# Inner rows of a quantised feed-forward handled by pairs of chunks, rows of x half a tile ahead

## What was changed

The inner rows are quantised by pairs of chunks: tops, mask, scale, inverse, GpSimd's multiply, clamp and rescale each run once on 1,024 columns where they ran twice on 512. Products stay at 512 columns, but the two of a pair stand back to back at the head of each half tile. The clamp and rescale of a pair come after the two products of the next half tile. The quantisation of x starts half a tile earlier. TensorE's order and ScalarE's order are as they were; TensorE's transpose of a chunk now waits for the rescale of its whole pair.

```diff
@@ tiles
-            inner = sb("inner", [P, 2, 512], F32)
-            fine = sb("fine", [P, 3, 512], F32)
-            q8 = sb("q8", [P, 3, 512], F8)
+            NQ = NJ // 2
+            inner = sb("inner", [P, 2, 1024], F32)
...
+            class Place:
+                def __init__(self, name, cols, sems):
+                    self.fine, self.q8 = sb(name + "_fine", [P, cols], F32), sb(name + "_q8", [P, cols], F8)
...
+            pair_place = [Place(f"pair{u}", 1024, i_step) for u in range(2)]
+            x_place = Place("row", D, x_step)
@@ GpSimd
-                    for j in range(NJ):
-                        divide(inner[:, j % 2, :], j % 2, i_step, n * NJ + j)
-                        if j == 0 and after:
-                            divide(x_sb[:, 1 - u, :], 2, x_step, n + 1)
-                        if j == 1 and twice_before:
+                    for q in range(NQ):
+                        divide(inner[:, q, :], pair_place[q], n * NQ + q)
+                        if q == 0 and twice_before:
                             root(n - 2)
+                    if twice_after:
+                        divide(x_sb[:, u, :], x_place, n + 2)
@@ TensorE
                 def turn_i(n, j):
                     s = n * NJ + j
-                    pe.wait_ge(i_quant, s + 1)
+                    pe.wait_ge(i_quant, n * NQ + j // 2 + 1)
@@ VectorE
+                def rescale_pair(n, q):
+                    wait(dve, i_copied, n * NJ + 2 * q)
+                    dve.sem_inc(idle, 1)
+                    rescale(pair_place[q], n * NQ + q, iq[:, 2 * q:2 * q + 2, :].rearrange("p j i -> p (j i)"), i_quant)
...
+                def product(n, j):
+                    dve.wait_ge(gated, n * NJ + j + 1)
+                    nc.vector.tensor_tensor(inner[:, j // 2, j % 2 * 512:(j % 2 + 1) * 512], g_sb[:, j % 2, :], gu_ps[:, j % 2, 1, :],
+                                            ALU.mult).then_inc(inner_ready, 1)
...
+                    for q in range(NQ):
+                        at, s = pair_place[q], n * NQ + q
+                        product(n, 2 * q)
+                        product(n, 2 * q + 1)
+                        if q == 0:
+                            if after:
+                                clamp_x(n + 1)
+                            if twice_before:
+                                measure(n - 2)
+                            if before:
+                                clamp_pair(n - 1, NQ - 1)
+                            if after:
+                                rescale_x(n + 1)
+                            if before:
+                                rescale_pair(n - 1, NQ - 1)
+                        else:
+                            if twice_after:
+                                dve.wait_ge(x_in_sem[u], (i + 1) * 16 + 16)
+                                find_top(x_sb[:, u, :], x_place)
+                            if twice_before:
+                                normalise(n - 2)
+                            clamp_pair(n, 0)
+                            if twice_after:
+                                mask(x_place, n + 2)
+                            rescale_pair(n, 0)
+                        dve.wait_ge(inner_ready, n * NJ + 2 * q + 4)
+                        find_top(inner[:, q, :], at)
...
+                        mask(at, s)
...
+                        make_scale(at, s)
+                        if q == 1 and before:
                             add_residual(n - 1, i + u - 1, 1 - u)
...
+                        invert(at, s)
+                        if q == 1 and twice_after:
+                            invert(x_place, n + 2)
```

More of the change, by code:

```diff
@@ L2172, in mx_ffn, with blocks, wide @@
             g_sb = sb("g_sb", [P, 2, 512], F32)
-            inner = sb("inner", [P, 2, 512], F32)
-            fine = sb("fine", [P, 3, 512], F32)
-            q8 = sb("q8", [P, 3, 512], F8)
+            NQ = NJ // 2
+            inner = sb("inner", [P, 2, 1024], F32)
             iq = sb("iq", [P, NJ, 512], BF16)
             iqT = sb("iqT", [P, 2, KC, P], BF16)
-            top = sb("top", [P, 3, NB], F32)
-            scale = sb("scale", [P, 3, NB], F32)
-            inverse = sb("inverse", [P, 3, NB], F32)
+            class Place:
+                def __init__(self, name, cols, sems):
+                    self.fine, self.q8 = sb(name + "_fine", [P, cols], F32), sb(name + "_q8", [P, cols], F8)
+                    self.top, self.scale, self.inverse = [sb(f"{name}_{k}", [P, cols // MXB], F32) for k in ("top", "scale", "inverse")]
+                    self.sems = sems
+                def blocks(self, ap):
+                    return ap.rearrange("p (b e) -> p b e", e=MXB)
+                def wide(self, ap):
+                    return ap[:, :].rearrange("p (b o) -> p b o", o=1).to_broadcast([P, ap.shape[1], MXB])
             r_sb = sb("r_sb", [P, D], F32)
@@ L2251, in _, with divide, steps @@
             def _(pool):
[L2252 to L2259, removed]
-                    for j in range(NJ):
-                        divide(inner[:, j % 2, :], j % 2, i_step, n * NJ + j)
-                        if j == 0 and after:
-                            divide(x_sb[:, 1 - u, :], 2, x_step, n + 1)
-                        if j == 1 and twice_before:
+                def divide(src, at, s):
+                    pool.wait_ge(at.sems["inverted"], s + 1)
+                    nc.gpsimd.tensor_tensor(at.blocks(at.fine[:, :]), at.blocks(src), at.wide(at.inverse),
+                                            ALU.mult).then_inc(at.sems["divided"], 1)
+                def steps(n, u, twice_before=True, twice_after=True):
+                    for q in range(NQ):
+                        divide(inner[:, q, :], pair_place[q], n * NQ + q)
+                        if q == 0 and twice_before:
                             root(n - 2)
+                    if twice_after:
+                        divide(x_sb[:, u, :], x_place, n + 2)
                 def root(n):
@@ L2269, in root @@
                     nc.gpsimd.tensor_tensor(rstd[:, :], veps[:, :], c.half[:, 0:1], ALU.pow).then_inc(rstd_ready, 1)
-                divide(x_sb[:, 0, :], 2, x_step, 0)
+                divide(x_sb[:, 0, :], x_place, 0)
+                divide(x_sb[:, 1, :], x_place, 1)
                 steps(0, 0, twice_before=False)
@@ L2276, in _ @@
                     steps(i * 2 + 1, 1)
-                steps(N - 2, 0)
-                steps(N - 1, 1, after=False)
+                steps(N - 2, 0, twice_after=False)
+                steps(N - 1, 1, twice_after=False)
                 root(N - 2)
@@ L2396, in _ @@
                 dve.sem_inc(inner_ready, 2)
[L2400 to L2420, removed]
+                def find_top(src, at):
+                    nc.vector.tensor_reduce(at.top[:, :], at.blocks(src), AX_X, ALU.max,
+                                            apply_absolute_value=True).then_inc(at.sems["topped"], 1)
@@ new lines, in mask, with make_scale @@
+                def mask(at, s):
+                    dve.wait_ge(at.sems["topped"], s + 1)
+                    nc.vector.tensor_scalar(at.top[:, :].bitcast(I32), at.top[:, :].bitcast(I32), EXPONENT, None,
+                                            ALU.bitwise_and).then_inc(at.sems["masked"], 1)
+                def make_scale(at, s):
+                    dve.wait_ge(at.sems["masked"], s + 1)
+                    nc.vector.tensor_scalar(at.scale[:, :], at.top[:, :], TINY, 16.0, ALU.max, ALU.mult).then_inc(at.sems["scaled"], 1)
@@ L2421, in clamp, with invert @@
+                def invert(at, s):
+                    dve.wait_ge(at.sems["scaled"], s + 1)
+                    nc.vector.reciprocal(at.inverse[:, :], at.scale[:, :]).then_inc(at.sems["inverted"], 1)
+                def clamp(at, s):
+                    dve.wait_ge(at.sems["divided"], s + 1)
                     dve.sem_inc(idle, 1)
-                    nc.vector.tensor_scalar(q8[:, a, :], fine[:, a, :], 7.5 / 64, -7.5 / 64, ALU.min, ALU.max,
-                                            saturate=False).then_inc(sems["clamped"], 1)
@@ L2425, in rescale @@
-                def rescale(a, sems, s, dst, done):
-                    dve.wait_ge(sems["clamped"], s + 1)
+                    nc.vector.tensor_scalar(at.q8[:, :], at.fine[:, :], 7.5 / 64, -7.5 / 64, ALU.min, ALU.max,
+                                            saturate=False).then_inc(at.sems["clamped"], 1)
+                def rescale(at, s, dst, done):
+                    dve.wait_ge(at.sems["clamped"], s + 1)
                     dve.sem_inc(idle, 1)
-                    wide = scale[:, a, :].rearrange("p (b o) -> p b o", o=1).to_broadcast([P, NB, MXB])
-                    nc.vector.tensor_tensor(dst.rearrange("p (b e) -> p b e", e=MXB),
-                                            q8[:, a, :].rearrange("p (b e) -> p b e", e=MXB), wide, ALU.mult).then_inc(done, 1)
@@ L2432, in clamp_chunk, with clamp_pair @@
[L2432 to L2436, removed]
```

(45 more changed lines are left out.)

## What the kernel has to compute

```python
def _quantize_mx(x, ebits, mfrac, emax_elem, max_norm):
    xb = x.reshape(shp[:-1] + (shp[-1] // 32, 32))
    amax = jnp.max(jnp.abs(xb), axis=-1, keepdims=True)
    sexp = jnp.floor(jnp.log2(jnp.where(amax == 0, 1.0, amax))) - emax_elem
    scale = jnp.exp2(jnp.clip(sexp, -127.0, 127.0))
    return (_quantize_elem(xb / scale, ebits, mfrac, max_norm) * scale).reshape(shp)
...
def _mx_linear(x, w):
    return jnp.einsum('bsh,oh->bso', _q_act(x), _q_w(w))
gate = _mx_linear(x, w_gate)          # 512 -> 2048
up = _mx_linear(x, w_up)              # 512 -> 2048
inter = jax.nn.silu(gate) * up
ffn = _mx_linear(inter, w_down)       # 2048 -> 512, inter quantised again
x = _layernorm(x + ffn, axis=-1)
```

## Where the time went without the edit

| what | value |
|---|---|
| median of 3 executions | 2534.7 us (2532.56 to 2540.56) |
| the profiled execution's own time | 2535.12 us |
| its span | 2533.5 us |
| VectorE busy over the span | 1627.2 us (64%) |
| TensorE matmul busy over the span | 2050.9 us (81%) |
| gate and up, all of the stage (L2300) | 127.2 us busy, 24.9 us idle before, 23.7 of it until a product |
| GpSimd multiply by the inverse, 512 columns (L2256) | 1047 ns each |
| tops of 512 columns of x (L2401) | 680 ns each |
| normalised row of 512 columns (L2466) | 540 ns each |

### Its profile

The page is one execution under the profiler, slowest core; times in us unless marked ns, Lnnn a source line. Parts: engine busy times, 40 slices in busy tenths (PEclk is TensorE's granted clock), DMA queues, the critical chain, the costliest instruction groups (busy, mean ns, idle before and its releaser), DMA issues. The chain is left out here.

```text
span 2533.5 us, 45688 instructions
## 1 busy us (share of the span) xinstructions
PE 2050.9 (81%) x14866; PEld 1660.1 (66%) x14867; DVE 1627.2 (64%) x3404; ACT 830.8 (33%) x2423; POOL 1199.0 (47%) x1556
## 2 busy tenths in 40 slices
PE   6999967776799999789999148888669999757776
PEld 5777746776798999678888135656458777533332
DVE  4666637996877666644433547677446666548887
ACT  3444522210411111112112135454435555433332
POOL 2444437985455555443431625555325554413332
PEclk9999979995899999999999568889679999889998
DMA  4222326552633333343331630110031120041111
GB/s 150 76 91 109 117 103 149 130 112 81 212 118 113 106 99 104 130 137 128 126 126 66 235 133 25 34 50 25 35 133 35 50 66 17 34 133 38 46 50 42
DMA packets 116958, 238.37 MB, mean 94 GB/s; under 512 B 12576, under 2 KB 33696, under 8 KB 114816
## 3 DMA queue, kind: packets, MB, share of 16 engines
q1 hardware_dynamic: 97792, 180.56, 21.3%
q0 software_dynamic: 9856, 39.85, 4.8%
q10 hardware_dynamic: 9216, 16.78, 3.2%
HBM read 160.97 MB, written 76.19 MB: 94 GB/s over the span
## 5 line engine op out<-in xcount | busy, mean ns | idle before, releaser
L92 PE MATMUL moes_gu_ps<-moes_xT_hi,moes_wu_hi 128*128 128x256 f32 x704 | 202.9, 288 | 6.6 <-DVE moes_wd_lo L1767 6.6
L93 PE MATMUL moes_gu_ps<-moes_xT_lo,moes_wu_hi 128*128 128x256 f32 x704 | 202.5, 288 | 0.0
L94 PE MATMUL moes_gu_ps<-moes_xT_hi,moes_wu_lo 128*128 128x256 f32 x704 | 202.2, 287 | 0.0
L92 PE MATMUL moee_gu_ps<-moee_xT_hi,moee_w_hi 128*128 128x256 f32 x504 | 146.5, 291 | 28.3 <-issue 28.3
L448 POOL TENSOR_SCALAR cross_p_sb<-cross_p_sb,cross_rsum 128x256 f32<-128x256 f32 x256 | 117.6, 479 | 105.6 <-DVE cross_rsum L857 105.6
L448 POOL TENSOR_SCALAR mha_p_sb<-mha_p_sb,mha_rsum 128x128 f32<-128x128 f32 (+1 forms) x256 | 103.8, 426 | 123.2 <-DVE mha_rsum L857 123.2
L716 ACT ACTIVATE cross_p_sb<-cross_s_ps,cross_nmax 128x256 f32<-128x256 f32 x256 | 118.6, 490 | 132.3 <-DVE cross_nmax L851 132.3
L448 POOL TENSOR_SCALAR gqa_p_sb<-gqa_p_sb,gqa_rsum 128x128 f32<-128x128 f32 (+1 forms) x256 | 117.6, 459 | 73.8 <-DVE gqa_rsum L857 55.6
L2256 POOL TENSOR_TENSOR mxf_fine<-mxf_inner,mxf_inverse 128x512 f32<-128x512 f32 x64 | 67.0, 1047 | 174.8 <-DVE mxf_inverse L2417 174.8
L716 ACT ACTIVATE mha_p_sb<-mha_s_ps,mha_nmax 128x128 f32<-128x128 f32 (+1 forms) x256 | 105.0, 436 | 132.7 <-DVE mha_nmax L848 132.2
L716 ACT ACTIVATE gqa_p_sb<-gqa_s_ps,gqa_nmax 128x128 f32<-128x128 f32 (+1 forms) x256 | 105.0, 437 | 129.7 <-DVE gqa_nmax L848 129.7
(11 more groups left out here) (477 smaller groups left out, 6985.4 us busy)
## 6 DMA issues: line engine op xcount, KB each, us to landing
moee_wraw<-in_moe_experts POOLq DMA_DIRECT2D x24, 768.0 KB, 5.4
sorted_x<-mha_zeros SPq DMA_DIRECT2D x16, 1024.0 KB, 7.8
moes_mx_w<-in_mx_weights SPq DMA_DIRECT2D x48, 256.0 KB, 2.8
moee_x_sb<-sorted_x SPq DMA_DIRECT2D x22, 512.0 KB, 3.9
sorted_y<-moee_o_sb SPq DMA_DIRECT2D x21, 512.0 KB, 3.0
moes_stage<-in_moe_shared SPq DMA_DIRECT2D x11, 768.0 KB, 4.5
convb_strip_hi<-strips ACTq DMA_DIRECT2D x32, 256.0 KB, 3.6
convb_strip_lo<-strips ACTq DMA_DIRECT2D x32, 256.0 KB, 4.1
```

Of the source, the lines that this page charges most:

```text
L92: nc.tensor.matmul(out, lhs[0], rhs[0], start=first, stop=False)
L93: nc.tensor.matmul(out, lhs[0], rhs[1], start=False, stop=False)
L94: return nc.tensor.matmul(out, lhs[1], rhs[0], start=False, stop=last)
```

## Timing with the edit

New time over old: 1.0496, so slower.

The changed kernel takes 2662.1 us (median of four executions, 2657.47 to 2666.81) against 2536.0 us for the kernel before in the same comparison: ratio 1.0496, 95% interval 1.0468 to 1.0525. It is 126 us slower, outside the predicted range of 2592 to 2640 us.

The account below looks back on a forecast made before the run. The prediction took a loop through three engines as the bound: half tiles of 10.9 and 10.5 us, 21.4 us a tile against 16.1, so 5.3 us over some 15.5 tiles, 82 us more. It forecast 2616 us, range 2592 to 2640.

Parts of the forecast that it names:

- the loop: Closed circle through TensorE, ScalarE and VectorE in each half tile: 10.9 and 10.5 us, a tile 21.4 against 16.1.
- VectorE's other work: In the loop: x clamp 0.43 us, statistics 0.64, x rescale 0.68; in the other half tile, x tops, normalised row.
- GpSimd's multiply and the wide tops: GpSimd's pair, about 2.1 us, hidden; VectorE's tops and short operations, 2.3 us, fit behind TensorE's 6 us, save nothing.
- eight short VectorE operations: Taken out of each tile; with less clamp waiting, worth about 1.3 us a tile if VectorE set the pace.
- The step that failed: TensorE from a transpose to the silu behind the next gate and up: 3.06 us, twice 6.1 us.
- The other side: TensorE runs ahead, no product waits, VectorE alone sets the pace: 1.3 us less a tile, 2514 us; chance of faster 0.04.

## Looking back

### Why the prediction had the direction right and the size wrong

**The main cause.** TensorE works in a fixed order and needs a quantised pair before it may make the next gate and up. The change lets that pair come only after both products of the next half tile and VectorE's work between them and the clamp. So each half tile (two chunks) became one closed loop through TensorE, ScalarE and VectorE, and VectorE's wait for silus rose from 4.5 us in all to 165.0 us. With the transposes moved one place later in TensorE's program and all the wide operations kept, the kernel took 2558.9 us instead of 2662.1: 7.1 of the 8.0 us a tile that the change had cost were gone. Of these 8.0 us, 4.6 are the loop itself, and 3.4 come from TensorE's clock, which fell while TensorE waited in the loop.

**Right: the loop and that it makes the kernel slower.** The prediction named the chain (two rounds of TensorE, silu, product, VectorE's work up to the rescale) and made it 10.9 and 10.5 us a half tile, 21.4 us a tile. With TensorE kept busy by 36 transposes in each half tile whose results nobody reads, so that its clock stayed up (0.97), the tile took 20.65 us: the loop's terms were 0.75 us too large together. By an estimate from the profile, 0.6 us of that are the wide operations, which the prediction priced as two narrow ones: clamp and rescale of a pair took 0.68 + 1.22 = 1.90 us and not 2.22.

**Right: the place of VectorE's other work counts.** The prediction counted this work into the loop. Putting clamp, statistics and rescale of x and the tops and normalised row behind the pair's rescale, where TensorE works, took 2.6 us off each tile (2624.1 us in all) without removing one operation.

**Right: GpSimd's multiply and the wide tops are hidden.** Neither stands on the chain of the changed kernel, and VectorE's wait for GpSimd ahead of the clamp fell from 24.4 us in all to 0.4 us.

**A count that was off without harm.** The prediction took eight short VectorE operations out of each tile. The profile has 192 instructions fewer in 16 tiles, which is twelve a tile: two each of tops, mask, scale, inverse, clamp and rescale.

**Wrong: the pace of TensorE inside the loop.** The step that failed took transpose to silu as 3.06 us in both rounds, from a row of the kernel before, where TensorE hardly stood still: its longest wait for a quantised chunk or row was 2.4 us, and its granted clock from 2280 to 2500 us was 0.98. In the loop it stands idle 3.6 to 5.1 us in each half tile (4.2 or 4.7 in most). The granted clock then stood at 0.50 (1.2 GHz) when work came back: a gate and up took up to 3.62 us instead of 1.89, the four down matmuls 1.91 instead of 1.03. From the transpose to the end of the first gate and up one half tile took 2418.19 - 2412.47 = 5.7 us and the next 4.3 us, where the second round of the same half tile, at the high clock, took 3.1. The unread transposes measure the term: 24.1 us a tile without them, 20.65 with them, so 3.4 us a tile and 53 us of the kernel (2662.1 to 2609.1). The prediction had put this term at nothing. Without it the kernel came out at 2609 us, inside the predicted range; with it, outside. The Trainium skill, "TensorE: Matmul & The Clock Gate", section "HAM oscillation — how this bites in real kernels", describes a kernel whose matmul bursts are shorter than its waits for a DMA, and in which every burst starts at the low clock and pays again. The trace here agrees in how a burst starts (0.50 at its start, 0.97 later in it). It differs in two things: the wait is ended by VectorE, and the burst (2412.47 to 2421.11, 8.6 us) is longer than the wait ahead of it (4.2 us).

**The other side.** The prediction's strongest case against itself was that VectorE alone sets the pace, at 1.3 us less a tile (2514 us). That needed TensorE to run ahead. With TensorE moved ahead and its clock held up by unread transposes, a tile took 15.8 us, 0.3 us less than before, and the kernel 2538.5 us against 2534.3 (ratio 1.0016, interval 1.0000 to 1.0031). So most of that saving did not come even then. VectorE still waited, from 2280 to 2500 us 23.2 us for silus and 17.6 us for GpSimd's x rows, against 19.6 us for GpSimd and none for silus before, and the time behind the last product was 5.9 us longer. No run removed one of these alone, so which of them keeps the saving small is open.

### What to carry to other kernels

When work is batched into larger pieces on one engine, look at each in-order consumer and ask what it must now wait for before it may start the work that feeds the batch; if the answer leads back to the batching engine, add up the whole circle instead of one engine's busy time. If that circle leaves TensorE idle for longer than it ever is in the kernel at hand (4.2 to 4.7 us here, against 2.4 at most before), do not price the matmuls behind the wait by rows of a busy stretch alone. Work out the time for the low clock too: the first gate and up took up to 3.62 us there instead of 1.89. Moving the consumer one piece of independent work ahead was worth 103 us here, the order of VectorE's operations 38 us.

### What the runs showed of the hardware

- Work that is thrown away shortened the kernel: 36 transposes in each half tile (2.17 us on TensorE) took 53 us off, with a granted clock of 0.97 instead of 0.78 between 2280 and 2500 us.
- Independent transposes of 128 columns ran at 2.17 / 36 = 0.06 us each at full clock, where 0.1 us had been estimated from groups of four that took 0.39 us.
- GpSimd multiplied 1,024 columns in 1912 ns, against 1047 ns for 512, so the wide form saves 9%. VectorE's rescale saved 10% (1221 ns against twice 681). Its clamp of 1,024 columns took 680 ns against twice 430 for clamps of 512 that ran alone, 21% less; the mean of 574 ns before is higher because 15 clamps, about one in each tile, ran beside GpSimd's multiply of the x rows and took 1.14 us.
